# FFN stage order on ScalarE and VectorE, finer rotary counts for TensorE, and cached register values

## What was changed

Four edits. On ScalarE `inverse_std` goes between the two halves of sequence 1's softmax. On VectorE `normalise_mid` goes ahead of `invert_sums` at the start of a slot. `qk_rotated` is counted after each of the two rotary products (q and k), not once for both, and TensorE's projection waits for each bank separately. `nc.disable_value_cache`, which `build` sets to True, is now True only for SyncE's stream of the FFN and False from there on, so that in the other engines' streams a register value that was computed once can be used again.

```diff
-                   qk_inv=2, qk_rotated=2, qk_summed=2, ...
+                   qk_inv=2, qk_rotated=4, qk_summed=2, ...
...
             @block.sync
             def _(sp):
+                nc.disable_value_cache = True
+
...
+                nc.disable_value_cache = False
...
                     def project(b, parts=(0, 1, 2)):
                         if b == 0:
                             w(pe, "h_in", 2 * g + 2)
-                        if 0 in parts:
-                            w(pe, "qk_rotated", 2 * g + b)
                         for k in parts:
                             bank = (*qk_bank, v_bank)[k]
-                            if k == 2:
+                            if k < 2:
+                                w(pe, "qk_rotated", 4 * g + 2 * b - 1 + k)
+                            else:
                                 w(pe, "v_out", 2 * g + b)
...
-                    run(on2, (softmax, 1, (0, 1)))
+                    run(on2, (softmax, 1, (0,)))
                     run(on3, (inverse_std,))
+                    run(on2, (softmax, 1, (1,)))
                     run(on1, (copy_qk, 0, g, par))
...
-                        last = dve.tensor_tensor(rb..., x_turned, tab(2 + k)..., ALU.mult)
-                        if k == 1:
-                            last.then_inc(S["qk_rotated"], 1)
+                        dve.tensor_tensor(rb..., x_turned, tab(2 + k)..., ALU.mult)\
+                            .then_inc(S["qk_rotated"], 1)
...
-                    run(on3, (invert_sums, 1, g - 2))
                     run(on4, (normalise_mid,))
+                    run(on3, (invert_sums, 1, g - 2))
                     run(on2, (norms, 1, g - 1))
...
                     def sum_halves(b, g):
-                        w(pool, "qk_rotated", 2 * g + b + 1)
+                        w(pool, "qk_rotated", 4 * g + 2 * b + 2)
```

More of the change, by code:

```diff
@@ L1050, in ffn @@
         PER = dict(edge_in=1, h_in=2, qk_done=4, qkv_done=2, qk_squared=4, v_out=2, v_mixed_0=16, v_mixed_1=16, ss_in=2, ss_clipped=2, ss_log=2,
-                   qk_inv=2, qk_rotated=2, qk_summed=2, qk_normed=2, qk_turned=4, q_out=2, k_out=2, sim_done=4,
+                   qk_inv=2, qk_rotated=4, qk_summed=2, qk_normed=2, qk_turned=4, q_out=2, k_out=2, sim_done=4,
                    max_done=4, exp_done=4, sum_inv=2, p_normed=2, p_turned=4, p_out_lo=2, p_out_hi=2, pv_done=2,
@@ L1441, in rotate @@
                         dve.tensor_tensor(ra, x, tab(k), ALU.mult)
-                        last = dve.tensor_tensor(rb.rearrange("p h (t d) -> p h t d", t=2), x_turned,
-                                                 tab(2 + k).rearrange("p h (t d) -> p h t d", t=2), ALU.mult)
-                        if k == 1:
-                            last.then_inc(S["qk_rotated"], 1)
+                        dve.tensor_tensor(rb.rearrange("p h (t d) -> p h t d", t=2), x_turned,
+                                          tab(2 + k).rearrange("p h (t d) -> p h t d", t=2), ALU.mult)\
+                            .then_inc(S["qk_rotated"], 1)
                     def norms(b, g):
@@ L1511, in give_out @@
                             .then_inc(y_done, 1)
+                    run(on4, (normalise_mid,))
                     run(on3, (invert_sums, 1, g - 2))
-                    run(on4, (normalise_mid,))
                     run(on2, (norms, 1, g - 1))
```

## The computation

```python
for l in range(2):                                  # DEPTH
    h = shift_token(x)
    q, k, v = split(h @ wqkv, 3)                    # 8 heads of 64
    q, k = l2norm(q) * qs, l2norm(k) * ksc
    q, k = rotary_xpos(q, k)
    sim = where(mask, -max, q @ k.T)                # local windows of 64, own and previous
    x = x + (softmax(sim) @ v) @ wo
    h = shift_token(x)
    h = (h - mean(h)) / sqrt(var(h) + 1e-5) * lg + lb
    a, g = split(h @ w1 + b1, 2)
    x = x + (a * gelu(g)) @ w2 + b2
```

## Baseline

| what | value |
|---|---|
| median of 3 runs | 1232.46 us (1231.82 to 1232.66) |
| the profiled execution's own time | 1230.38 us |
| span in its profile | 1228.6 us |
| TensorE matmul (PE) busy | 1075.1 us, 88% |
| VectorE (DVE) busy | 836.3 us, 68% |
| ScalarE (ACT) busy | 827.6 us, 67% |
| GpSimd (POOL) busy | 586.5 us, 48% |

### Profiler output for the unedited kernel

The page is one execution under the profiler, slowest core; times in us unless marked ns, Lnnn a source line. Parts: engine busy times, 40 slices in busy tenths (PEclk is TensorE's granted clock), DMA queues, the critical chain, the costliest instruction groups (busy, mean ns, idle before and its releaser), DMA issues. The chain is left out here.

```text
span 1228.6 us, 36185 instructions
## 1 busy us (share of the span) xinstructions
PE 1075.1 (88%) x12472; PEld 738.3 (60%) x12472; DVE 836.3 (68%) x1458; ACT 827.6 (67%) x2301; POOL 586.5 (48%) x477
## 2 busy tenths in 40 slices
PE   8789999999968999999999866466899999999975
PEld 3377774767725667667676642122577666676664
DVE  3467775757836777777877636764787777777753
ACT  5445554545536888888888855833888888888873
POOL 2534432334726656556565501233656566565640
PEclk9989999999989999999999998777999999999998
DMA  2694332321011101002010000000101001110001
GB/s 85 151 240 117 52 60 38 52 35 23 2 30 31 36 19 35 17 17 60 17 34 17 18 2 16 0 26 17 36 19 37 17 24 36 34 34 17 21 15 35
DMA packets 31253, 48.37 MB, mean 39 GB/s; under 512 B 4196, under 2 KB 19512, under 8 KB 30904
## 3 DMA queue, kind: packets, MB, share of 16 engines
q1 hardware_dynamic: 31160, 47.09, 17.1%
HBM read 22.96 MB, written 7.34 MB: 25 GB/s over the span
## 5 line engine op out<-in xcount | busy, mean ns | idle before, releaser
L1138 PE MATMUL bank<-wqkv,h 128*128 (+1 forms) x384 | 204.1, 647 | 31.2 <-DVE rot_b L1442 19.4
L1566 POOL TENSOR_TENSOR rot_a<-rot_b,qk_scale 128x1024 f32<-128x1024 f32 x64 | 121.8, 1904 | 147.2 <-ACT qk_scale L1322 147.0
L1332 ACT ACTIVATE prob<-bank,neg_max 128x128 f32<-128x128 f32 x512 | 180.6, 385 | 11.2 <-DVE neg_max L1456 10.4
L1573 POOL TENSOR_TENSOR prob<-prob,p_inv 128x1024 f32<-128x1024 f32 x64 | 121.4, 1897 | 116.2 <-DVE p_inv L1462 116.2
L1560 POOL TENSOR_TENSOR rot_b<-rot_a,rot_b 128x1024 f32<-128x1024 f32 x64 | 151.0, 2359 | 17.0 <-DVE rot_b L1442 16.8
L466 POOL TENSOR_TENSOR feat_k<-x_ext 128x504 f32<-128x504 f32 x56 | 67.0, 1196 | 137.3 <-PE bank L766 137.2
L1138 PEld LDWEIGHTS bank<-wqkv,h 128*128 128x128 f32 x384 | 67.1, 200 | 104.0 <-issue 86.8
L1332 ACT ACTIVATION_READ_ACCUMULATOR prob<-bank,neg_max 128x1 f32 x512 | 114.8, 224 | 0.0
L1257 PE MATMUL bank<-hn,w 128*128 128x256 f32 (+1 forms) x384 | 95.2, 401 | 11.8 <-DVE hn L1492 11.8
L1310 ACT ACTIVATE qk_sq<-bank 128x512 f32<-128x512 f32 x128 | 72.7, 635 | 42.0 <-PE bank L1138 28.1
L902 DVE SCALAR_TENSOR_TENSOR sq_diag<-sq,square 128x512 f32<-128x512 f32 x64 | 62.3, 974 | 53.9 <-ACT sq L870 53.5
(11 more groups left out here) (176 smaller groups left out, 2822.2 us busy)
## 6 DMA issues: line engine op xcount, KB each, us to landing
v_mix<-v_nat SPq DMA_DIRECT2D x64, 256.0 KB, 3.5
parts_dram<-part SPq DMA_DIRECT2D x16, 384.0 KB, 6.2
q_stack<-parts_dram SPq DMA_DIRECT2D x48, 128.0 KB, 4.7
k_stack<-parts_dram SPq DMA_DIRECT2D x48, 128.0 KB, 7.3
rot<-in_rot SPq DMA_DIRECT2D x2, 1024.0 KB, 5.9
wqkv<-in_wqkv SPq DMA_DIRECT2D x1, 1536.0 KB, 14.3
w<-in_w SPq DMA_DIRECT2D x4, 341.0 KB, 3.4
x_tok<-in_x SPq DMA_DIRECT2D x4, 256.0 KB, 3.9
```

What stands on the lines that cost most here:

```text
L1138: last = pe.matmul(bank[:, :], h[:, par, b, :], wqkv_flat[:, bass.ds(layer1 + k * INNER, INNER)], start=True, stop=True)
L1332: last = act.activation(prob[:, b, hd, :], sim_bank[half][:, hh * P:(hh + 1) * P], ACT.Exp, bias=neg_max[:, b, half, hh:hh + 1], accum_out ...
L1566: pool.tensor_tensor(rot_a[:, b, :].rearrange("p (h d) -> p h d", d=DH), rot_b[:, b, :].rearrange("p (h d) -> p h d", d=DH), qk_scale[:, b ...
L1573: pool.tensor_tensor(prob[:, b], prob[:, b], p_inv[:, b, :].unsqueeze(2).to_broadcast([P, HEADS, P]), ALU.mult)\
```

## A guess before measuring

TensorE was taken as close to the bound in the FFN slots, busy for 88% of the span. Terms of 8, 5 and 1 us sum to 14: 1232.5 - 14 = 1218.5 us, between 1206 and 1230.

## Timing with the edit

Faster: a run takes 3.1% less time than it did.

| | before | after |
|---|---|---|
| median | 1232.56 us (4 runs, 1231.82 to 1235.02) | 1195.72 us (4 runs, 1189.72 to 1199.45) |
| the profiled execution's own time | 1230.38 us | 1199.45 us |
| span in its profile | 1228.6 us | 1197.7 us |
| executed instructions | 36185 | 34194 |
| TensorE matmul (PE) busy | 1075.1 us | 1062.3 us |

The ratio is 0.9693, with a 95% interval of 0.9651 to 0.9736: 36.8 us less, where 14 were forecast. The count of matmuls is the same (12472), so what went is idle time, counted as such or hidden as short gaps in the modelled busy time, and small instructions.

What follows compares the result with a forecast made beforehand.

Steps and rivals of the forecast that it cites:

- The normalised values: On VectorE in an FFN slot: started when the rotary product ends at 581.60, done by about 582.9, 0.6 to 0.7 us sooner.
- The later inverses of the softmax sums: About 1.4 us later; GpSimd has room. Opposite case: transposes wait, about 1242 us; chance of slower by over 0.2%: 0.11.
- the cached register values: Shorter gaps, such as the 0.41 us between VectorE's two normalising instructions, partly register work: 1 us on the path.
- 13 us for the reordering: FFN slots: 8 us from q's projection not waiting for k's rotary product, 5 us from layer-norm values coming sooner.
- the 31.2 us before the projections: TensorE's idle time there, 19.4 us of it for the rotary product, spread over 32 slots: about 1 us a slot.
- the separate counts: q projection no longer waits for the k half of the rotary product: 8 of the 19.4 us won.
- the earlier layer-norm values: Inverse deviation 1.38 us earlier, normalised values sooner for v projection and hidden layer: about 0.15 us a slot, 5 us.
- the next wait stands close behind: Before TensorE's projections: the reason for counting only 8 of the 19.4 us of rotary-product waiting as won.

## Afterwards

### Why the time fell further than predicted

The main cause of the fall from 1232.56 to 1195.72 us is that TensorE, which sets the length of every FFN slot, lost most of its waits there, by two ways of like weight. The reordering (separate counts of the rotary products, layer-norm values earlier) won 29.9 us alone; keeping register values (the value cache) won 21.7 us alone. Together they won 36.8, since they shorten the same waits in part: in the loops TensorE waited 6.9 us for rotary products before, and the traces list none of it with the values kept and nothing reordered, and none with the reordering alone.

**What was right.** TensorE was named as the bound, with its waits at the slot's start, for the rotary product and the layer-norm values. Both were seen to shrink: its idle time before the projections fell from 31.2 to 12.5 us, 5.6 of them still for the rotary product instead of 19.4, and that before the hidden layer from 11.8 to 7.9. The normalised values were forecast at about 1.3 us after the rotary product; after the change that is 533.33 to 534.45, 1.1 us. The later inverses of the softmax sums did no harm, as forecast: GpSimd waited 10 us more for them, and in the loops neither trace has TensorE idle for GpSimd before the transposes of the probabilities.

**The step that failed first: the cached register values at 1 us.** They are worth 21.7 us alone, and 36.8 - 29.9 = 6.9 us on top of the reordering. By the loop slot (the time from one start of the normalised values to the next in the loops, 22.02 us before) it is more: it goes from 21.38 to 20.74 us, so 24 slots give 15 us. The time outside the loops varies by several us from call to call: behind the loops, from the loop's last start of the normalised values to the last of the call, the profile after took 58.2 us in the first call and 54.3 in the second. The prediction took one gap of 0.41 us, where the two normalising instructions stand, and weighed part of that. But a slot has many such places, on all engines: at the one line of code that issues most waits, 160 us of the trace of before (440 to 600 us) have 408 register instructions (`FUSED_REGOPS`) on TensorE, 350 on ScalarE, 249 on VectorE and 84 on GpSimd. In the trace of before they were plain to see: between the down projection's end and the addition that follows it VectorE executed four register instructions of up to 138 ns, from 579.1 to 579.7 us, and the gap was 0.64 or 0.65 us in every loop slot; with the values kept it was 0.39 and 0.21, and outside the loops, where the addresses are constants, 0.10 to 0.12 from the start. On VectorE that addition stands ahead of the rotary products for which TensorE waits. TensorE's own register work counted as well: with the cache on for TensorE alone the time between its second similarity and the transposes behind it fell from 1.52 to 1.33 us, and the slot from 22.02 to 21.68. With the cache on for the three other engines alone the slot fell to 21.36, and the 6.9 us that TensorE waited for rotary products in the loops went.

The Trainium skill's page "Perfetto Trace Analysis", section "Sequencer Loop", has a sequencer read the next instruction, push an engine instruction into a queue, and start a control instruction in ucode. If register instructions are read that way, one behind the other, they hold back what stands behind them in the stream; the trace agrees in the order, with the four instructions from 579.1 us and the addition behind them at 579.7.

**The second step that failed: 13 us for the reordering, which won 29.9 alone.** As a loop slot the size was close: 22.02 to 21.38 us is 0.64, and 24 such slots give 15 us. But the two FFN calls (from the first call's first projection to the next block, and from the second call's layer norm to the end) took 788.8 us in the profile of before and 760.2 us in that of the reordering alone, 28.7 less. About half of that lay outside the loops, where the pipeline fills and drains and fewer parts run. The prediction divided the 31.2 us before the projections evenly over 32 slots, 1 us each. In the trace of before they are not even: of the 19.4 us for the rotary product 12.5 are eight waits in the slots ahead of the loops, four in each call, and 6.9 lie in the 24 loop slots. The waits of 11.8 us before the hidden layer are the last three of each call, behind the loops.

Ahead of the loops the separate counts alone cut the 12.5 us to 5.6. TensorE's projections there, in the first call: the two largest of the four waits before, then the two that are left with the separate counts alone:

```profile
360.70 5.49 PE L1138 MATMUL bank<-wqkv,h 128*128 128x512 f32 x6 [3.27 <-DVE rot_b L1442]
377.13 1.98 PE L1138 MATMUL bank<-wqkv,h 128*128 128x512 f32 x4 [1.85 <-DVE rot_b L1442]
365.58 4.54 PE L1138 MATMUL bank<-wqkv,h 128*128 128x512 f32 x6 [2.08 <-DVE rot_b L1442]
379.99 2.32 PE L1138 MATMUL bank<-wqkv,h 128*128 128x512 f32 x4 [0.66 <-DVE rot_b L1442]
```

Behind the loops the earlier layer-norm values alone cut the 11.8 us to 8.2. In the last slot but one of the first call TensorE's timeline shows, before and after:

```profile
712.66 2.86 PE L1257 MATMUL bank<-hn,w 128*128 128x256 f32 x12 [2.08 <-DVE hn L1492]
697.50 2.86 PE L1260 MATMUL bank<-hn,w 128*128 128x256 f32 x12 [0.67 <-DVE hn L1495]
```

2.08 us of waiting for the layer-norm values became 0.67, as with the reordering alone. Not all of the 28.7 us need be the change's: behind the loops the second call of the profile of before took 3.2 us longer than its first (59.6 and 56.4 us), with the same instructions; with the reordering alone both took 54.5.

**The split between the two reorderings was wrong, too.** The prediction gave 8 us to the separate counts and 5 to the earlier layer-norm values. Alone the counts won 2.3 us, within what the measurement can't tell, and the order 15.7. In its profile the counts alone shortened the stretch from a call's first projection to its first normalised values by 4.9 us in both calls together and the loop slot by nothing that counts (22.00 us): TensorE came to the v projection earlier and waited there for the layer-norm values, 12.1 of 24.7 us before the projections instead of 3.3 of 31.2, and before the hidden layer it waited 11.8 us for them as before. With the order alone the rotary product kept 19.5 us. Only both together take both waits from the loops: 29.9 us against 18.0 for the sum of each alone. The prediction had said that the next wait stands close behind, and then added the two terms as if they were independent.

**What stays open.** How the feeders' part splits between VectorE, ScalarE and GpSimd was not tried. The start of the first FFN call varied by 7 us between profiles of kernels with the same code ahead of it, and the slots behind the loops by 3 to 4 us between the two calls of one profile; the cause of both is open, and the measured differences in whole times are uncertain by a few us for them.

### What to carry to other kernels

In a loop with a register index, look at what the sequencers execute between a wait and the instruction behind it, on the engine that bounds the slot and on those that release it: here some 90 fewer executed instructions a slot were worth 1 us of 22, and two thirds of that came from engines that were 48% to 68% busy. Two waits that end close to each other must be taken away together: the separate counts alone gave 0.2%, the earlier layer-norm values alone 1.2%, both 2.5%. Before dividing an idle time by the number of slots, look where it lies: the wait for the rotary product was 0.3 us in a loop slot and 1.6 us on average in the slots that fill the pipeline.

### What the runs showed that was not expected

In the loop slot, reuse of register values adds up over the engines almost exactly: 0.34 us on TensorE, 0.66 us on the three others, 0.97 with all. And a register instruction is not small beside the work that it precedes: on VectorE, at the line of the addition behind the down projection, `FUSED_REGOPS` took a median of 135 ns, four of them 0.4 to 0.5 us, about as long as the addition itself (0.48 us).
